# Stores of the split K tiles issued on ScalarE's queue instead of SyncE's

## The chip, the cores and the metric

The kernel runs on the 8 cores of one Trainium2 chip. Every core runs the same program on its own data: a batch (of 2) and a quarter of that batch's 1024 query tokens. No core waits for another. The metric is the device time of one execution in microseconds, which the slowest core sets.

## What is computed

Two blocks, each a cross-attention followed by a feed-forward part, with a layer norm ahead of each part and the input added behind it. The reference, cut to what matters:

```python
x = x + L0_xattn(layernorm(x), ctx)    # q,k,v = linear; softmax(q k^T / sqrt(512)) v; (x + attended) @ Wo.T + bo
x = x + L0_ffn(layernorm(x))           # x + a LoRA mixture: the top 2 of 8 experts, gated by the batch's first token
x = x + L1_xattn(layernorm(x), ctx, ctx, mask)
#   k = split_heads(ctx @ Wk + bk)     # 16 heads of 32, 2048 keys
#   attn = softmax(q k^T / sqrt(32) + mask * -1e9)
x = x + L1_ffn(layernorm(x))           # (gelu((x U1) V1 + b1) U2) V2 + b2
```

x is 2x1024x512, ctx is 2x2048x512, all in float32. The change concerns the K of the second attention (`ctx @ Wk + bk`).

## The kernel before

Each core holds 256 query tokens and works through all 2048 keys of its batch. Three stages follow each other: the first holds block 0, the K, V and Q projections of block 1 and the first scores; the second is the attention of block 1 head by head; the third is the last projection and the feed-forward part. The first stage is where the change lies.

**Split products.** TensorE works on operands that are cut into a high part (rounded) and a low part (what is left), so that a product takes three matmuls. ScalarE makes the high part, VectorE or GpSimd (POOL) the low one by subtraction.

**The order.** `ORDER` is one list of steps, written out by hand, and every engine's program walks it: each takes from a step what is its own. The part of the list that matters here:

- `split 0`, `folded`, `split 1`, then `k(0,0) k(0,1)`, `split 2`, `small`, `k(0,2) k(0,3)`, four `score` steps, `split 3`, `k(1,0)` to `k(1,3)`, four `score` steps, `split 4`, and so on;
- `k(2,2)`, `peak_turn`, `k(2,3)`, `peak`, `exp`, `total`, `part 0`, `k(3,0) k(3,1)`, `part 1`, `k(3,2) k(3,3)`, `attend 0`, `part 2`, `split_ctx 2`, `attend 1`, `part 3`, `split_ctx 3`, `split_w 0`, `attend 2`, `sums`, `split` of the value weights, `attend 3`, `attended`, then `v` and `value` steps.

`split i` turns a loaded 1 MB piece (`stage`) into its two parts; pieces 1 to 4 are the transposed context (`ctxT`), piece 9 is `wv`. `part n` and `split_ctx n` make the two operands of `attend n`, 48 matmuls of block 0's attention.

**A K tile.** `k(n,i)` is a tile of 128 rows of K and 512 keys; there are 16. TensorE computes it with 12 matmuls (line 164, called from `k` in `tensor`) into one of four PSUM banks that a ring of steps shares; step number r of the ring waits until step r-4 has been read out. ScalarE reads the bank, adds the bias and writes the high part (`k_part[0]`, line 566). VectorE then reads bank and high part and writes the low part (`k_part[1]`, line 718), and the bank is free. Both parts, 256 KB each, go to a scratch tensor in DRAM (`scratch_k`, lines 377 to 379); the second stage loads them back by heads. There are four `k_part` slots: ScalarE's line 565 waits for the stores of the tile four before (`k_stored`).

**The queues.** SyncE (SP) has no arithmetic; it issues nearly all transfers, in its program's order. A K tile's stores stand at the place of the tile's step: SP waits for ScalarE and VectorE to be done with the tile, and issues two transfers. The loads of the pieces stand between them: `load_piece(i + 4)` at `split i` (lines 380 to 382), `wv` at `attend 0` behind a wait for the end of `attend 0`. ScalarE's queue carries three small loads at the start and nothing after.

Of the kernel before, what the change touches and what calls it, by code (L numbers as in the profile page):

```python
# [8 lines left out]
F32 = mybir.dt.float32  # L9
# [44 lines left out]
PIECES = ["wk1"] + [("ctxT", n) for n in range(NCH)] + [("ctx", n) for n in (0, 2, 1, 3)] + ["wv1"]  # L54
VALUE_PIECE = PIECES.index("wv1")
SLOTS = 4
# [45 lines left out]
ORDER = block_one_order()  # L102
# [180 lines left out]
def first_stage(nc, d, s, sh, m, sem):  # L283
# [56 lines left out]
    def sync(sp):  # L340
        def wide(w):
            return w.rearrange("(t p) n -> p t n", p=P)

        def load_piece(i):
            slot, what = i % SLOTS, PIECES[i]
            if i >= SLOTS:
                before = PIECES[i - SLOTS]
                if before[0] == "ctx":
                    sp.wait_ge(attend_done, before[1] + 1)
                else:  # L350
                    sp.wait_ge(dve_done, DVE_AT[("split", i - SLOTS)])
                    sp.wait_ge(pool_done, POOL_AT[("split", i - SLOTS)])
            if what[0] == "ctxT":
                src = wide(d["ctxT"])[:, :, what[1] * 512:(what[1] + 1) * 512]
            elif what[0] == "ctx":
                src = wide(d["ctx"])[:, what[1] * CT:(what[1] + 1) * CT, :]
            else:
                src = wide(d[what])
            sp.dma_start(stage[slot][:, :, :], src).then_inc(stage_loaded[slot], 16)

        for t, at, rows in TILES[:QT]:
            sp.dma_start(xs[0:rows, t, :], d["x"][at:at + rows, :]).then_inc(x_loaded[t], 16)
        for k in range(CT):
            sp.dma_start(w_q_v[:, k, :], d["wq0T"][cols(k), :]).then_inc(wq0_loaded[k], 16)
        sp.dma_start(w_k[:, :, :], wide(d["wk0"])).then_inc(wk0_loaded, 16)
        for i in range(SLOTS):
            load_piece(i)
        sp.dma_start(mask_int[:, :], d["mask"].rearrange("(p n) -> p n", p=P)).then_inc(small_loaded, 16)
        for dst, src in ((bv0, "bv0"), (bk1, "bk1"), (bq1, "bq1"), (bv1, "bv1")):
            sp.dma_start(dst[:, :], d[src]).then_inc(small_loaded, 16)  # L370
        for step in ORDER:
            kind = step[0]
            if kind == "k":
                i = K_ORDER.index(step)
                sp.wait_ge(act_done, ACT_AT[step])
                sp.wait_ge(dve_done, DVE_AT[step])
                for half in range(2):
                    sp.dma_start(s["k"][half, step[2], :, step[1] * 512:(step[1] + 1) * 512],
                                 k_part[half][i % K_SLOTS][:, :].bitcast(F32)).then_inc(k_stored[i % K_SLOTS], 16)
            elif kind == "split" and step[1] + SLOTS < len(PIECES):  # L380
                load_piece(step[1] + SLOTS)
                if step[1] == 3:
                    sp.dma_start(bo0[:, :], d["bo0"].partition_broadcast(P)).then_inc(bias0_loaded, 16)
                    sp.dma_start(bo1[:, :], d["bo1"].partition_broadcast(P)).then_inc(bias_loaded, 16)
            elif kind == "attend" and PIECES.index(("ctx", step[1])) + SLOTS < len(PIECES):
                load_piece(PIECES.index(("ctx", step[1])) + SLOTS)
            elif kind == "small":
                for half, src in enumerate((mask_hi[:, :].bitcast(F32), mask_lo[:, :])):
                    sp.wait_ge(dve_done, DVE_AT[step])
                    sp.dma_start(s["mask"][half].rearrange("(p n) -> p n", p=P), src).then_inc(mask_stored, 16)  # L390
            elif step == ("split_ctx", 0):
                sp.wait_ge(ring_done, RING_AT[("folded", CT - 1)] + 1)
                sp.dma_start(w_q_v[:, :, :], wide(d["wv0T"])).then_inc(wv0_loaded, 16)
            elif kind == "peak":
                for dst, src in ((down_w, "downT"), (router, "routerT")):
                    sp.dma_start(dst[:, :, :], wide(d[src])).then_inc(lora_loaded, 16)
                sp.dma_start(up_w[:, :], d["up"]).then_inc(lora_loaded, 16)
            elif step == ("value", CT - 1):
                sp.wait_ge(ring_done, RING_AT[step] + 1)
                sp.dma_start(w_q_v[:, :, :], wide(d["wq1"])).then_inc(wq1_loaded, 16)  # L400
            elif step == ("attend", 1):
                sp.wait_ge(attend_done, 2)
                sp.dma_start(raw_w[1][:, :, :], wide(d["wo0T"])).then_inc(wo0_loaded, 16)
            elif step == ("attend", NCH - 1):
                sp.wait_ge(attend_done, NCH)
                sp.wait_ge(mask_stored, 32)
                for i in range(K_SLOTS):
                    sp.wait_ge(k_stored[i], 32 * len(K_ORDER) // K_SLOTS)
                sp.wait_ge(dve_done, DVE_AT[("split", VALUE_PIECE)])
                sp.wait_ge(pool_done, POOL_AT[("split", VALUE_PIECE)])  # L410
                for head in range(HPQ):
                    sh.load_head(sp, head)
            elif step in (("v", 1, CT - 1), ("v", NCH - 1, CT - 1)):
                sp.wait_ge(ring_done, RING_AT[step] + 1)
                for head in ((6, 7) if step[1] == 1 else (8, 9)):
                    sh.load_head(sp, head)
            elif step == ("out0", QT):
                sp.wait_ge(ring_done, RING_AT[step] + 1)
                for quad in range(QUADS):
                    sh.load_q_rows(sp, quad)  # L420
                sh.load_head(sp, HPQ + 1)
            elif step == ("query1", QUADS - 1):
                for quad in range(QUADS):
                    sp.wait_ge(act_done, ACT_AT[("query1", quad)])
                    sp.wait_ge(dve_done, DVE_AT[("query1", quad)])
                    for head in range(HPQ):
                        sh.load_q(sp, quad, head, [half[head * HD:(head + 1) * HD, quad, :] for half in q_part])
                    if quad == 0:
                        sp.wait_ge(ring_done, RING_AT[step] + 1)
                        sh.load_head(sp, HPQ)  # L430
# [63 lines left out]
    def scalar(act):  # L494
# [3 lines left out]
        act.dma_start(bk0[:, :], d["bk0"]).then_inc(query_loaded, 16)  # L498
        act.wait_ge(const_ready, CONSTS)
        nc.scalar.activation(lexp[:, 0:1], one_cell[:, :], ACT.Exp).then_inc(table_loaded, 1)  # L500
        for step in ORDER:
            kind = step[0]
            if step in RING_AT and increments(step)[0]:
                act.wait_ge(ring_done, RING_AT[step] + 1)
            if kind == "split":
# [1098 lines left out]
```

## Time and profile before

| what | us |
|---|---|
| three runs | 343.83, 344.18, 347.47 (median 344.18) |
| the profiled execution | 347.5 |
| its span on the slowest core (4) | 345.8 |
| spans of cores 0 to 7 | 341.9, 341.5, 340.5, 340.9, 345.8, 345.5, 341.9, 341.4 |
| busy on core 4 | TensorE 327.8, VectorE 223.1, ScalarE 150.3, GpSimd 115.4 |

A span runs from a core's first instruction to its last. The device time holds the slowest span and 1.7 us around it (347.5 - 345.8). In the trace a transfer's row on a queue (`SPq`, `ACTq`) shows how long its issue took, not its movement. `PE` are the matmuls, `PEld` the weight loads beside them. The number in brackets behind a row is how long its engine was idle before it, and what ended that. A name such as `k_part` stands for all its buffers.

### The profile page before, as it was taken

To read this page: it belongs to the slowest core of one execution; us is meant where nothing else is said; L and a number is where in the kernel's file an instruction comes from. 1 tells how busy PE (TensorE), PEld (TensorE's weight loads), DVE (VectorE), ACT (ScalarE), POOL (GpSimd) and SP (SyncE) were. 2 spreads that over 40 slices of the span, in tenths; PEclk is the share of its full clock that TensorE was granted. 3 is DMA by queue.
4 is the path that set the end of the run, shared out by engine and by line. 5 is a ranking of instruction groups with operands and counts; after the bars stand their busy time and mean duration, and the time that the engine had idled before them with its cause. 6 is when DMAs were issued, how large, how long until landed. Compare 5 with 4: busy or idle time off the path is not lost.

```text
span 345.8 us, 6346 instructions; the slowest of 8 cores (340.5 to 345.8 us)
## 1 busy us (share of the span) xinstructions
PE 327.8 (95%) x2401; PEld 258.4 (75%) x2401; DVE 223.1 (65%) x383; ACT 150.3 (43%) x235; POOL 115.4 (33%) x94
## 2 busy tenths in 40 slices
PE   1999997999999889999999999999999999999896
PEld 1888986898899878677888866666666666564695
DVE  5483742988737762723648888887886984785411
ACT  1374313314827351051321144565555565982363
POOL 5030300600670062480400007657756757300400
PEclk9999999999999999999999999999999999999999
DMA  6999999499699359640635117109604990000001
GB/s 162 307 309 300 138 194 276 146 173 203 173 165 204 120 116 224 175 93 0 140 89 130 51 50 168 36 2 230 138 0 121 293 216 14 0 2 2 2 16 46
DMA packets 23214, 45.18 MB, mean 131 GB/s; under 512 B 4618, under 2 KB 7690, under 8 KB 21500
## 3 DMA queue, kind: packets, MB, share of 16 engines
q1 hardware_dynamic: 22892, 44.76, 54.0%
q8 instruction: 20, 0.33, 0.4%
q10 hardware_dynamic: 292, 0.01, 0.1%
q14 instruction: 10, 0.08, 0.1%
HBM read 34.03 MB, written 8.93 MB: 124 GB/s over the span
## 4 chain that ended last, share of the span: by engine, by line
PE 74%; DMA 15%; DVE 5%; ACT 3%; SPq 1%; POOL 1%; issue 1%; DVEq 0%; ACTq 0%
PE ps L164 15%; PE ps L898 13%; PE ps L1083 9%; PE ps L1289 9%; PE ps L1277 8%; PE ps L858 6%; DMA scratch_k<-k_part 5%; DMA stage<-in_ctxT 5%; DMA stage<-in_wv 5%; PE ps L1296 4%; DVE part_max L1217 3%; PE ps L1491 2%; PE ps L1485 2%; PE ps L1455 2%; PE ps L932 2%; ACT ctxT L512 1%
## 5 line engine op out<-in xcount | busy, mean ns | idle before, releaser
L1138 ACT ACTIVATE exps<-ps 128x1024 f32<-128x1024 f32 x64 | 62.9, 1024 | 40.6 <-PE ps L1277 40.6
L1114 POOL TENSOR_TENSOR pair_sum<-exps,exps 128x1024 f32<-128x1024 f32 x24 | 57.2, 2385 | 66.8 <-ACT exps L1138 66.8
L1217 DVE TENSOR_REDUCE part_max<-ps 128x1 f32<-128x512 f32 x96 | 61.3, 681 | 13.7 <-PE ps L1083 13.4
L898 PE MATMUL ps<-w_kv,ctxT 128*128 128x512 f32 x192 | 48.6, 397 | 2.4 <-POOL w_kv L482 2.4
L1083 PE MATMUL ps<-k_aug,q_aug 100*128 100x512 f32 x128 | 48.1, 429 | 0.8 <-DVE part_max L1217 0.7
L164 PE MATMUL ps<-ctxT,w_kv 128*128 128x512 f32 x192 | 45.0, 391 | 0.2 <-POOL ctxT L482 0.2
L898 PEld LDWEIGHTS ps<-w_kv,ctxT 128*128 128x128 f32 x192 | 35.8, 188 | 11.1 <-DVE oT L761 2.6
L1277 PEld LDWEIGHTS ps<-q_aug,k_aug 100*128 100x128 f32 x256 | 36.9, 188 | 6.8 <-issue 2.1
L164 PEld LDWEIGHTS ps<-ctxT,w_kv 128*128 128x128 f32 x192 | 35.6, 188 | 7.7 <-issue 0.4
L1277 PE MATMUL ps<-q_aug,k_aug 100*128 100x256 f32 x256 | 40.5, 286 | 0.0
L1289 PE MATMUL ps<-exps,v_sb 128*32 128x256 f32 x512 | 34.4, 385 | 0.0
L1083 PEld LDWEIGHTS ps<-k_aug,q_aug 100*128 100x128 f32 x128 | 23.0, 188 | 14.9 <-DVE part_max L1217 10.9
L569 ACT ACTIVATE v_sb<-ps 128x512 f32<-128x512 f32 x16 | 9.6, 598 | 48.5 <-PE ps L898 48.5
L164 PE MATMUL ps<-folded,ctxT 128*128 128x258 f32 x192 | 23.8, 283 | 2.1 <-DVE k_part L718 2.1
L566 ACT ACTIVATE k_part<-ps,bk 128x512 fp32r<-128x512 f32 x16 | 10.9, 687 | 34.1 <-PE ps L164 20.9
L164 PEld LDWEIGHTS ps<-folded,ctxT 128*128 128x128 f32 x192 | 23.5, 189 | 2.5 <-DVE k_part L718 2.3
L718 DVE SCALAR_TENSOR_TENSOR k_part<-ps,bk,k_part 128x512 fp32r<-128x512 f32 x16 | 11.7, 739 | 19.1 <-ACT k_part L566 17.9
L766 DVE TENSOR_REDUCE early_max<-ps 128x1 f32<-128x1024 f32 x16 | 19.5, 1224 | 5.2 <-PE ps L1083 5.2
L1289 PEld LDWEIGHTS ps<-exps,v_sb 128*32 128x32 f32 x512 | 13.5, 109 | 12.4 <-issue 5.4
L932 PE MATMUL ps<-exps_high,ctx_high 128*128 128x258 f32 x64 | 18.3, 285 | 0.0
L932 PE MATMUL ps<-exps_high,ctx_low 128*128 128x258 f32 x64 | 18.1, 282 | 0.0
L932 PE MATMUL ps<-exps_low,ctx_high 128*128 128x258 f32 x64 | 18.0, 282 | 0.0
(194 smaller groups left out, 495.7 us busy)
## 6 DMA issues: line engine op xcount, KB each, us to landing
k_aug<-scratch_k SPq DMA_DIRECT2D x48, 256.0 KB
scratch_k<-k_part SPq DMA_DIRECT2D x32, 256.0 KB, 10.1
stage<-in_ctxT SPq DMA_DIRECT2D x4, 1024.0 KB, 17.7
stage<-in_ctx SPq DMA_DIRECT2D x4, 1024.0 KB, 10.7
q_aug<-q_part SPq DMA_DIRECT2D x48, 32.0 KB, 1.9
w_q_v<-in_wq0T SPq DMA_DIRECT2D x4, 256.0 KB, 7.2
w_k<-in_wk SPq DMA_DIRECT2D x1, 1024.0 KB, 11.0
stage<-in_wk SPq DMA_DIRECT2D x1, 1024.0 KB, 14.3
```

What stands on the lines that cost most here:

```text
L164: last = nc.tensor.matmul(out, w, x, start=(k == 0), stop=(k == len(pairs) - 1))
L766: v.tensor_reduce(m.early_max[:, i // 2, i % 2:i % 2 + 1], ps[:, at:at + 2, :].rearrange("p n k -> p (n k)"), AX_X, ALU.max).then_inc(dve_ ...
L858: last = mm(out, w, x, start=(k == 0), stop=(k == len(pairs) - 1))
L898: last = mm(out, w, x, start=(j == 0), stop=(j == len(pairs) - 1))
L932: last = mm(ps[:, c, 0:NT], rows[a][:, k, cols(c)], exps[b][:, k, :], start=(n + k + i == 0), stop=(n == NCH - 1 and k == CT - 1 and i == ...
L1083: return nc.tensor.matmul(out, q_aug[u][:, h, cols(t)], k_aug[(u * HPQ + h) % HEAD_SLOTS][:, n * 512:(n + 1) * 512], start=True, stop=True)
L1114: nc.gpsimd.tensor_tensor(pair_sum[j % 2][:, :, :], probs[2 * j % P_SLOTS][:, :, :], probs[(2 * j + 1) % P_SLOTS][:, :, :], ALU.add).then_ ...
L1138: nc.scalar.activation(probs[g % P_SLOTS][:, :, :].rearrange("p (a b) q -> p a (b q)", a=2), ps[:, at:at + 2, :], ACT.Exp).then_inc(exp_do ...
L1217: v.tensor_reduce(part_max[:, h * QT + t, n:n + 1], ps[:, bank, :], AX_X, ALU.max).then_inc(first_read, 1)
L1277: last = mm(ps[:, SECOND[g % 2] + h // 2, h % 2 * OWN:(h % 2 + 1) * OWN], k_aug[(u * HPQ + h) % HEAD_SLOTS][:, cols(kt)], q_aug[u][:, h, : ...
L1289: last = mm(ps[h * HD:(h + 1) * HD, BOTH, 0:OWN], v_sb[kt // CT][:, kt % CT, (u * HPQ + h) * HD:(u * HPQ + h + 1) * HD], probs[g % P_SLOTS ...
L1296: last = mm(ps[h * HD:(h + 1) * HD, bank, at:at + OWN], ones[:, 0:HD], exps[:, h, :], start=begin, stop=end, skip_group_check=True)
```

## The change

The two stores of each K tile leave SP's program. ScalarE issues them at the head of the step that follows the tile in `ORDER`, behind the same two waits (for its own high part and for VectorE's low part). All 16 tiles are followed by another step, so all 32 transfers move.

```diff
         for step in ORDER:
             kind = step[0]
-            if kind == "k":
-                i = K_ORDER.index(step)
-                sp.wait_ge(act_done, ACT_AT[step])
-                sp.wait_ge(dve_done, DVE_AT[step])
-                for half in range(2):
-                    sp.dma_start(s["k"][half, step[2], :, step[1] * 512:(step[1] + 1) * 512],
-                                 k_part[half][i % K_SLOTS][:, :].bitcast(F32)).then_inc(k_stored[i % K_SLOTS], 16)
-            elif kind == "split" and step[1] + SLOTS < len(PIECES):
+            if kind == "split" and step[1] + SLOTS < len(PIECES):
                 load_piece(step[1] + SLOTS)
...
-        for step in ORDER:
+
+        def store_k(step):
+
+            i = K_ORDER.index(step)
+            act.wait_ge(act_done, ACT_AT[step])
+            act.wait_ge(dve_done, DVE_AT[step])
+            for half in range(2):
+                act.dma_start(s["k"][half, step[2], :, step[1] * 512:(step[1] + 1) * 512],
+                              k_part[half][i % K_SLOTS][:, :].bitcast(F32)).then_inc(k_stored[i % K_SLOTS], 16)
+
+        for i_step, step in enumerate(ORDER):
             kind = step[0]
+            if i_step > 0 and ORDER[i_step - 1][0] == "k":
+                store_k(ORDER[i_step - 1])
```

First place: ScalarE's program from `part 0` to `split_ctx 2`. `k_part_102` to `k_part_105` are the high parts of the four slots, `k_part_106` to `k_part_109` the low parts; `exps_high` is the high part that `part n` makes. Before:

```order
L550 ACTIVATE exps_high_64<-probsT 128x1032 [waits act_done]
L566 ACTIVATE k_part_102<-ps,bk 128x512 [waits k_stored0,ring_done]
L566 ACTIVATE k_part_103<-ps,bk 128x512 [waits k_stored1,ring_done]
L550 ACTIVATE exps_high_65<-probsT 128x1032 [waits act_done]
L566 ACTIVATE k_part_104<-ps,bk 128x512 [waits k_stored2,ring_done]
L566 ACTIVATE k_part_105<-ps,bk 128x512 [waits k_stored3,ring_done]
L550 ACTIVATE exps_high_64<-probsT 128x1032 [waits attend_done,act_done]
L527 ACTIVATE ctx_high_67<-stage_61 128x512 [waits attend_done,stage_loaded2]
```

And with the change:

```order
L555 ACTIVATE exps_high_64<-probsT 128x1032 [waits act_done]
L571 ACTIVATE k_part_102<-ps,bk 128x512 [waits k_stored0,ring_done]
L501 DMA scratch_k<-k_part_102 128x512 [waits dve_done,act_done]
L501 DMA scratch_k<-k_part_106 128x512
L571 ACTIVATE k_part_103<-ps,bk 128x512 [waits k_stored1,ring_done]
L501 DMA scratch_k<-k_part_103 128x512 [waits dve_done,act_done]
L501 DMA scratch_k<-k_part_107 128x512
L555 ACTIVATE exps_high_65<-probsT 128x1032 [waits act_done]
L571 ACTIVATE k_part_104<-ps,bk 128x512 [waits k_stored2,ring_done]
L501 DMA scratch_k<-k_part_104 128x512 [waits dve_done,act_done]
L501 DMA scratch_k<-k_part_108 128x512
```

Behind each of the four K tiles ScalarE now has a wait for VectorE and two issues, and what stood right behind the tile stands behind those.

Second place: SP's program between the `split 2` and `split 4` steps. `stage` loads are pieces of context. Before:

```order
L359 DMA stage_61<-in_ctx 128x4x512 [waits pool_done,dve_done]
L390 DMA scratch_mask<-mask_hi 128x16 [waits dve_done]
L390 DMA scratch_mask<-mask_lo 128x16 [waits dve_done]
L378 DMA scratch_k<-k_part_104 128x512 [waits dve_done,act_done]
L378 DMA scratch_k<-k_part_108 128x512
L378 DMA scratch_k<-k_part_105 128x512 [waits dve_done,act_done]
L378 DMA scratch_k<-k_part_109 128x512
L359 DMA stage_62<-in_ctx 128x4x512 [waits pool_done,dve_done]
```

With the change:

```order
L359 DMA stage_61<-in_ctx 128x4x512 [waits pool_done,dve_done]
L383 DMA scratch_mask<-mask_hi 128x16 [waits dve_done]
L383 DMA scratch_mask<-mask_lo 128x16 [waits dve_done]
L359 DMA stage_62<-in_ctx 128x4x512 [waits pool_done,dve_done]
```

The loads keep their order among themselves, and no store stands between them any more.

## Rows read from the trace of the kernel before

**Rows 1.** Cores: span of each, mean granted TensorE clock

```profile
core 0: 341.9 us, clock 1.000
...
core 2: 340.5 us, clock 0.998
...
core 4: 345.8 us, clock 1.000
```

**Rows 2.** Waits of core 4, 0 to 170 us: total, times, longest

```profile
ACT k_part L566 <- DMA scratch_k<-k_part: 8.8, 2, 5.1
...
ACT w_kv L512 <- DMA stage<-in_wv: 5.2, 1, 5.2
...
PE ps L898 <- POOL w_kv L482: 2.4, 1, 2.4
...
PE ps L164 <- DVE k_part L718: 2.1, 1, 2.1
```

**Rows 3.** TensorE's waits on core 0, the second longest

```profile
PE ps L1083 <- DVE part_max L1217: 0.7, 2, 0.4
```

**Rows 4.** Chain that ended last, core 4: start us, us, what

```profile
39.70 18.81 DMA scratch_k<-k_part
...
102.41 16.19 DMA stage<-in_wv
```

**Rows 5.** Line 378, the stores of K: issue ns, then landing

```profile
L378 SPq DMA_DIRECT2D scratch_k<-k_part x32: 319/426/1280, 30.9 to 98.8; - x32
...
DMA to landing us min/median/max: 3.5/10.1/18.8
```

**Rows 6.** DMA traffic in 40 slices of 1 us, 16 to 56 us

```profile
GB/s 236 305 317 338 326 348 336 342 266 199 151 232 369 369 317 324 348 352 182 129 152 176 115 86 109 121 209 254 365 348 215 43 76 131 133 182 205 223 191 205
```

**Rows 7.** The page's DMA queues: packets, MB, share

```profile
q10 hardware_dynamic: 292, 0.01, 0.1%
```

**Rows 8.** Timeline of SP from 31 us: start, us, queue, line

```profile
30.89 0.82 SPq L378 DMA_DIRECT2D scratch_k<-k_part  x2
```

**Rows 9.** Timeline of ScalarE, 31 to 47 us

```profile
32.31 2.19 ACT L512 ACTIVATE ctxT<-stage 128x512 fp32r<-128x512 f32 x4
```

**Rows 10.** Timeline of VectorE, 31 to 47 us

```profile
32.52 0.75 DVE L718 SCALAR_TENSOR_TENSOR k_part<-ps,bk,k_part 128x512 fp32r<-128x512 f32 x1 [1.70 <-ACT k_part L566]
...
36.80 0.62 DVE L718 SCALAR_TENSOR_TENSOR k_part<-ps,bk,k_part 128x512 fp32r<-128x512 f32 x1
37.95 0.75 DVE L718 SCALAR_TENSOR_TENSOR k_part<-ps,bk,k_part 128x512 fp32r<-128x512 f32 x1 [0.54 <-ACT k_part L566]
```

**Rows 11.** Timeline of TensorE, 31 to 47 us

```profile
36.96 5.91 PE L164 MATMUL ps<-folded,ctxT 128*128 128x258 f32 x48
42.71 4.51 PE L164 MATMUL ps<-ctxT,w_kv 128*128 128x512 f32 x19
```

**Rows 12.** Timeline of ScalarE, 81 to 112 us

```profile
87.47 4.49 ACT L573 ACTIVATE probsT<-probsT 128x1032 f32<-128x1032 f32 x4 [2.02 <-DVE probsT L732]
91.86 1.05 ACT L550 ACTIVATE exps_high<-probsT 128x1032 fp32r<-128x1032 f32 x1
92.82 1.25 ACT L566 ACTIVATE k_part<-ps,bk 128x512 fp32r<-128x512 f32 x2
...
102.48 1.07 ACT L550 ACTIVATE exps_high<-probsT 128x1032 fp32r<-128x1032 f32 x1 [5.11 <-PE ps L932]
```

**Rows 13.** Timeline of VectorE, 81 to 112 us

```profile
85.55 0.75 DVE L718 SCALAR_TENSOR_TENSOR k_part<-ps,bk,k_part 128x512 fp32r<-128x512 f32 x1 [1.16 <-PE ps L917]
...
92.94 1.28 DVE L751 TENSOR_TENSOR exps_low<-probsT,exps_high 128x1032 fp32r<-128x1032 f32 x1 [2.09 <-ACT exps_high L550]
...
104.73 2.49 DVE L739 TENSOR_TENSOR ctx_low<-stage,ctx_high 128x512 fp32r<-128x512 f32 x4
```

**Rows 14.** Timeline of SP, 81 to 112 us

```profile
94.97 4.46 SPq L378 DMA_DIRECT2D scratch_k<-k_part  x8
...
108.14 0.38 SPq L403 DMA_DIRECT2D stage<-in_wo0T  x1
```

## The prediction

> **What bounds the kernel now.** I read the spans of the cores first. Core 4 takes 345.8 us, core 0 341.9, core 2 340.5 [rows 1], all at the full granted clock, on the same program. Something that differs between cores costs the slowest about 4 us. The table of waits names it. On core 4 TensorE waits 2.1 us for VectorE's `k_part` and 2.4 us for POOL's `w_kv` [rows 2]; together 4.5 us. Behind both stands a transfer: ScalarE waits 8.8 us, in two waits, for stores of K, and 5.2 us for the load of `wv` [rows 2]. On core 0 TensorE has neither wait: its second longest, 0.7 us, already belongs to the second stage [rows 3]. The chain of core 4 says the same: a store of K takes 18.81 us and the `wv` load 16.19 us from issue to landing, both on the chain [rows 4], where the median store takes 10.1 and the fastest 3.5 [rows 5].
>
> Why they are slow shows in the traffic by microsecond: loads move at 317 to 369 GB/s (29 to 34 us), then the slices from 35 to 43 us, in which the first stores go, stand at 86 to 182, two at 348 to 365 (44 to 46 us) carry a load again, and the slice from 47 us falls to 43 [rows 6]. One queue works through its transfers in turn, and stores move at a quarter to a half of a load's rate.
>
> So there are two kinds of core: those with DMA waits on TensorE, and those where TensorE is simply full. The change can help only the first kind; whatever it costs ScalarE, it costs on all.
>
> **What it removes.** SP loses 32 issues. They are no bound there: the loads behind them wait for `split` steps, which come later than the K tiles ahead. The two waits for `k_stored` should go: the tiles `k(1,2)` and `k(1,3)` wait for stores that stood behind a load of 1 MB, and those now sit in a queue with stores alone. Core 4 gets back up to 2.1 us of TensorE. The `wv` load no longer stands behind the last eight stores; up to 2.4 us come back there [rows 2].
>
> **What it adds.** On ScalarE, behind each K tile: the wait until VectorE has the low part, and two issues. A pair of issues takes 0.82 us on SP [rows 8]; I take the same on ScalarE. The wait: VectorE starts 0.1 us after ScalarE and takes 0.75 [rows 10]. So a K tile occupies ScalarE 1.7 us longer. ScalarE has the time (150.3 of 345.8 us busy), and where the next K tile's matmuls are awaited anyway this costs nothing. It costs where something else is queued behind the stores. I walked all 16 places; two matter.
>
> *Place A, `k(0,1)` to `score`.* VectorE ends `k(0,1)` at 33.27 [rows 10]; the pair of issues ends at 34.2, so `split 2` starts there and not at 32.31 [rows 9]: 1.9 late. VectorE follows: it reached `k(0,2)` 4.5 us after ScalarE began `split 2` (36.80 - 32.31), so now at 38.7, done 39.3. ScalarE issues that store until 40.2, then makes `k(0,3)` (0.69), and VectorE ends it at 41.8 instead of 38.7 [rows 10]. TensorE meanwhile computes four `score` tiles from 36.96 on, 1.44 each (to 42.71) [rows 11]; the fourth, due at 41.3, needs the bank of `k(0,3)`. **0.5 us lost.**
>
> *Place B, `part 0` to `attend 2`.* Before, ScalarE runs `part 0` at 91.86 and two K tiles behind it without a gap [rows 12]. Now in turn: VectorE, held by `part 0` until 94.22 [rows 13], ends `k(3,0)` where SP issued it, 94.97 [rows 14]; pair to 95.8. `k(3,1)`: ScalarE to 96.5, VectorE to 97.35, pair to 98.25. `part 1` to 99.3, `k(3,2)` to 99.9; VectorE does `part 1` (1.28) and `k(3,2)` to 101.3, pair to 102.2. `k(3,3)`: 102.9, 103.75, pair to 104.65. `part 2` then starts at 104.65 instead of 102.48 [rows 12], 2.17 later, and VectorE's last work for `attend 2` ends at 109.4 instead of 107.22 (104.73 + 2.49) [rows 13]. TensorE wants it at 107.9: `attend 1` ends at 108.14, where SP sends the load that waits for it [rows 14], and the next matmul is issued 0.3 ahead of an end. **1.5 us lost**; of the 2.17, 0.6 was slack.
>
> *Costed at nothing.* `k(2,3)` ahead of `exp`: VectorE ends at 86.3 [rows 13], pair to 87.2, `exp` starts at 87.47 [rows 12] as it waits for VectorE anyway. The cover is 0.3 us; an issue of 1.28 [rows 5] would use it up and cost 0.6. `split 4` and `split_ctx 1` also start some 2 us later, but the `score` and `attend` steps that read them are far behind.
>
> Bounds for the unknown, an issue on ScalarE: the stores' shortest on SP is 0.32, the longest 1.28 [rows 5]. With 0.32 throughout, B is 0.8 shorter over its eight issues and A 0.4: 0.8 us lost in all. With 1.28 throughout B grows by 7 us. I take the 0.82 pair, since the median issue is 0.43.
>
> **The queues.** Before, ScalarE's queue carried 292 packets in all [rows 7]. Now it carries the stores. I assume that both queues are served side by side, so that `wv` passes the store backlog. Stores 3 and 4 of B are issued some 5 us later than before (98.8 was the last [rows 5], now 104.2). If they take 18.8 us, the longest seen, they land at 123, and VectorE's `attended` waits for all of them.
> The Trainium skill (DMA: Bandwidth & Descriptors, Queues, rings and completion order) says that each DMA engine goes round the queue rows that have work, packet by packet; by it `wv` shares with the stores instead of waiting for them, which is the assumption. The same page (Issuing engines are not separate DMA queues) speaks against the change: all issuing engines feed the same 16 DMA engines, and a second one saves issue time only. By that rule the stores stay as slow as rows 6 show and the backlog drains no sooner: the time it gives is that of the second rival if the last stores are as late as the latest before.
>
> **The sum.** TensorE-bound cores lose 0.5 + 1.5 = 2.0. Core 0: 341.9 + 2.0 = 343.9. Core 4: 345.8 + 2.0 - 2.1 - 2.4 = 343.3; if `wv` lands no earlier, the 1.5 of B vanish into the wait for it, and it is 345.8 + 0.5 - 2.1 = 344.2. All cores meet near 344, and with 1.7 around the span this execution would take 345.6 instead of its own 347.5. But the median of the runs is 344.18, 3.3 below the profiled one: its slowest span is about 342.5, that of a core without DMA waits. It is 0.6 above core 0, which I put down to small DMA waits that go as well: 341.9 + 2.0 + 1.7 = **345.6** for the median too.
>
> **Rivals.**
> *The stalls are covered (ends on the other side).* If ScalarE's chain in B is 1.5 us shorter (short issues, or smaller lags between engines than I put down), TensorE-bound cores stay at 341.9 and only the DMA waits go: 341.9 + 1.7 = 343.6. For it: B rests on a chain of ten small steps. Against: each has its row. The point is 107.9 us for the end of `split_ctx 2` on VectorE. Even then core 2's 340.5 + 1.7 = 342.2 is the floor, so over 1% faster needs something no row shows.
> *Late stores stall `attended`.* If the stores of B land at 123 while `attend 3` ends near 121.1 (108.14 and two more of 5.73, the distance to the end of `attend 0` at 102.41 [rows 4, 14], and the 1.5), VectorE waits up to 1.9 us on every core: 345.6 + 1.9 = 347.5. For it: 18.81 was seen [rows 4]. Against: that one stood behind a load; and the median is 10.1 [rows 5]. It decides only if stores take over 17 us.
> *ScalarE is blocked by its queue.* If issues take over 0.66 us on average, as the slow ones on SP, B loses 2 us more, as eight of them stand in the chain: from 347.6 up, 350 at 0.95. Against: the queue holds few stores at a time.
> *It does nothing.* All of it hidden and the waits unchanged: 344.2. Place A alone argues against.
>
> **Chances.** Forecast (344.6 to 346.6) 0.58; stalls covered 0.15; nothing 0.05; late stores 0.12; blocked issues 0.10. The range leaves out about one in ten above and one below: 343.4 to 347.9. One per cent is 3.4 us, about what a measurement of this kernel can tell from no change. Faster by over 1% (under 340.7): 0.03, below the floor. Slower by over 1% (over 347.6): blocked issues and some of the late stores, 0.13. Within: 0.84.
>
> **What would show it.** In the trace after: ScalarE's queue with about 4,400 packets (292 and 32 x 128); no wait of ScalarE for stores of K near 50 to 58 us; TensorE waiting 0.5 us for VectorE's `k_part` near 41 us and 1.5 us for VectorE's `ctx_low` near 108 us, on every core; spans of all cores within 2 us, near 344; pairs of issues of 0.8 us. It is wrong if `part 2` starts before 103, if issues on ScalarE average over 0.6 us, if TensorE waits at `attended`, or if the slowest core still waits for `wv` by more than 1 us.

## The result and the profile after

The change made the kernel slower. Its executions took 350.87, 348.54, 348.77 and 351.38 us, median 349.82, where the kernel before has 344.24 (343.83 to 347.47); the ratio is 1.013 (95% interval 1.008 to 1.018). The prediction was 345.6, with a range up to 347.9: too low by 4.2 us. Ratios in this text leave out executions more than 1.5% above the fastest of the same kernel and those in which one die is over 1% longer than the other at a lower clock. In the profiled execution the spans are no longer those of [rows 1]. This is the view of the cores:

```profile
core 0: 345.7 us, clock 0.999
core 1: 343.4 us, clock 1.000
core 2: 349.1 us, clock 0.990
...
core 4: 346.6 us, clock 0.993
```

Core 1 is where the prediction wanted every core to be (341.5 before and 2.0 more), in part by luck: its start-up was 0.6 us shorter than before. Core 2, which was the fastest in [rows 1] at 340.5, is now the slowest. Its table of waits, and one line each of cores 1 and 4 behind it (total, times, longest):

```profile
PE ps L937 <- DVE ctx_low L744: 3.1, 1, 3.1
...
PE ps L164 <- DVE k_part L723: 0.7, 1, 0.7
```

```profile
PE ps L937 <- DVE ctx_low L744: 1.7, 1, 1.7
```

```profile
PE ps L937 <- DVE ctx_low L744: 3.0, 1, 3.0
```

The wait for `ctx_low` is the one forecast for place B. It stands on all eight cores, at 1.7 to 3.1 us instead of 1.5. TensorE's wait for `w_kv` of [rows 2] is gone everywhere. The chain that ended last on core 2 tells what made place B longer (start, us, what):

```profile
101.13 0.33 ACTq L501
...
101.49 0.46 ACTq L501
...
103.68 0.33 ACTq L501
...
104.03 1.89 ACTq L501
...
106.03 1.08 ACT exps_high L555
...
110.91 8.51 PE ps L937 x48
...
119.86 5.76 PE ps L937 x48
```

L501 is the new issue of a store on ScalarE. An ordinary pair is 0.33 and 0.46. The second issue of the last pair, that of `k(3,3)`, takes 1.89, and `part 2`, `ctx_low` and `attend 2` stand behind it. Then comes what the prediction had no term for: the 48 matmuls of `attend 2` take 8.51 us, those of `attend 3` 5.76. On core 1, which waited only 1.7, they take 6.01:

```profile
107.72 6.01 PE ps L937 x48
114.17 5.76 PE ps L937 x48
```

The windows of core 2 say why (columns: stretch, its length, busy of PE, PEld, DVE, ACT, POOL with counts, granted TensorE clock, DMA share, GB/s):

```profile
106.00:109.00 3.00, 1.76 (x15) 1.56 (x14) 1.87 (x3) 2.98 (x5) 0.00 (x0) 1.00 1.09 109
109.00:112.00 3.00, 1.09 (x5) 1.12 (x6) 3.00 (x5) 3.00 (x6) 0.00 (x0) 0.62 1.00 178
112.00:115.00 3.00, 3.00 (x16) 3.00 (x16) 3.00 (x6) 2.29 (x5) 0.00 (x0) 0.50 0.97 259
115.00:118.00 3.00, 3.00 (x21) 3.00 (x21) 1.73 (x3) 0.04 (x1) 0.00 (x0) 0.74 0.84 268
```

TensorE idled for 3.1 us, and behind that its granted clock fell from 1.00 to 0.50, that is from 2.4 to 1.2 GHz. Core 4 lost its clock in the same place (0.993 in all), and its `attend 2` took 7.51. Cores 3 and 5, which waited 2.9 and 2.7 us, kept it.

The issues explain the waits of all eight cores. With pairs of 0.81 throughout, a core waits 1.7. Core 2 has 1.44 more in its last pair (2.25): 3.1. Core 5 has 0.65 and 0.37 more in its last two: 2.7. Core 0 has 0.39 more, core 7 0.09: 2.1 and 1.8. Core 4 has 0.97 more in its last pair and core 3 0.11 and 0.20 in its last two. Both have a further delay from a place that the prediction costed at nothing, `k(2,3)` ahead of `exp`: there the second issue took 1.63 us on core 4 and 2.15 on core 3, and `part 0` came 0.4 and 0.9 us late, which makes their 3.0 and 2.9. Core 3, ScalarE:

```profile
84.89 2.50 ACTq L501 DMA_DIRECT2D scratch_k<-k_part  x2
87.43 3.93 ACT L578 ACTIVATE probsT<-probsT 128x1032 f32<-128x1032 f32 x4 [3.49 <-DVE probsT L737]
```

So core 2 goes from 340.5 to 349.1 in four pieces. Two rows after the change and the same two before it:

```profile
25.27 1.61 PE L164 MATMUL ps<-q_part,bias_w 128*128 128x258 f32 x12
...
102.07 0.37 SPq L359 DMA_DIRECT2D stage<-in_wv  x1
```

```profile
23.69 1.61 PE L164 MATMUL ps<-q_part,bias_w 128*128 128x258 f32 x12
...
99.26 0.38 SPq L359 DMA_DIRECT2D stage<-in_wv  x1
```

The first is chance: its first matmul on `bias_w` starts at 25.27 and before at 23.69, which is the start-up, ahead of any store; before the change this point lies between 23.7 and 25.2 on the eight cores. From there to the end of `attend 0`, where SP issues the load of `wv`, is place A and what follows it: 102.07 - 25.27 = 76.8 against 99.26 - 23.69 = 75.57, 1.2 more. The wait for `ctx_low` is 3.1, and the slow `attend 2` 8.51 - 6.01 = 2.5. Together 1.6 + 1.2 + 3.1 + 2.5 = 8.4 of the 8.6.

Last the stores themselves on core 2, by their line (issue ns minimum/median/maximum; landing), and the page's queue (the prediction expected about 4,400 packets):

```profile
L501 ACTq DMA_DIRECT2D scratch_k<-k_part x32: 325/340/1891, 31.4 to 104.0; - x32
...
DMA to landing us min/median/max: 4.1/9.0/14.2
```

```profile
q10 hardware_dynamic: 4900, 8.40, 12.5%
```

[Rows 5] are core 4's; like for like, over the eight cores, the median issue is 0.33 to 0.40 us (0.42 to 0.45 before), the median landing 6.9 to 10.1 (7.8 to 11.0) and the longest landing 13.2 to 14.7 (12.5 to 18.8). Core 2 itself, which had 7.8 before, is a little slower. ScalarE's waits for stores fell from 3.1 to 8.8 us on six cores to 2.4, 3.2 and 2.4 on three. The load of `wv` hardly changed: 11.0 to 15.9 us from issue to landing, where it was 8.7 to 16.2. The loss is in what ScalarE does in the meantime.

### The profile page after: what moved, and what is told of

Same layout as the page of the kernel before. It is cut to its first block, busy times and chain, and to the rows that moved or that the text cites. A ratio compares the mean times of both kernels' runs of the same rounds, so it can differ in the third digit from the quotient of the medians.

```text
span 349.1 us, 6346 instructions; the slowest of 8 cores (343.4 to 349.1 us)
## 1 busy us (share of the span) xinstructions
PE 331.8 (95%) x2401; PEld 262.0 (75%) x2401; DVE 224.1 (64%) x383; ACT 150.8 (43%) x235; POOL 114.9 (33%) x94
## 3 DMA queue, kind: packets, MB, share of 16 engines
q10 hardware_dynamic: 4900, 8.40, 12.5%
## 4 chain that ended last, share of the span: by engine, by line
PE 81%; DVE 10%; ACT 2%; ACTq 2%; issue 2%; DMA 1%; POOL 1%; SPq 0%; DVEq 0%
PE ps L164 15%; PE ps L903 12%; PE ps L1088 9%; PE ps L1294 9%; PE ps L1282 8%; PE ps L863 7%; PE ps L937 4%; PE ps L1301 4%; DVE part_max L1222 3%; PE ps L880 3%; PE ps L1496 2%; PE ps L1490 2%; PE ps L1460 2%; ACTq L501 2%; DVE k_part L723 2%; DVE ctxT L702 2%
## 5 line engine op out<-in xcount | busy, mean ns | idle before, releaser
L937 PE MATMUL ps<-exps_high,ctx_high 128*128 128x258 f32 x64 | 19.6, 306 | 3.1 <-DVE ctx_low L744 3.1
L937 PE MATMUL ps<-exps_low,ctx_high 128*128 128x258 f32 x64 | 19.2, 300 | 0.0
L937 PE MATMUL ps<-exps_high,ctx_low 128*128 128x258 f32 x64 | 19.1, 299 | 0.0
```

Source lines behind the costliest of these rows:

```text
L937: last = mm(ps[:, c, 0:NT], rows[a][:, k, cols(c)], exps[b][:, k, :], start=(n + k + i == 0), stop=(n == NCH - 1 and k == CT - 1 and i == ...
```

## The experiments

The runs went to several chips, and each is compared with the kernel before on its own chip. On some of them the granted clock is 0.81 (between its two levels of 1.2 and 2.4 GHz, 0.50 and 1.00) from about 20 to 180 us for every kernel, the one before too, and the times are near 362 us. The Trainium skill (TensorE: Matmul & The Clock Gate, Part 1: The HAM clock gate) tells of a third state, 13/16, that a current limit puts on a whole die under dense matmuls of several cores; the 0.81 agrees, while the full 1.00 that other chips kept under the same kernel does not, nor does that of two cores of a die beside two at 0.81, seen in some executions. What those chips can and cannot tell is said below.

### Is it the wait or the issue? Waits alone

```diff
+            if i_step > 0 and ORDER[i_step - 1][0] == "k":
+                act.wait_ge(dve_done, DVE_AT[ORDER[i_step - 1]])
```

This is the kernel before, with ScalarE only waiting for VectorE behind each K tile. The stores stay on SP.

> The kernel before, stores on SP, and ScalarE only waits for VectorE's low part at the head of the step behind each K tile. It tells the wait from the issue. Worked from the rows of before: four waits of 0.85 us put the end of k(3,3) at 100.2 us, still ahead of part 2 at 102.5. Theory 'ScalarE chain' with the issues as its main part: no wait of TensorE at attend 2, 344 like before. If the waits alone are the cause: a wait of 1 us or more at attend 2 and 346 or more. 'Two queues': 344.

Measured: ratio 1.004 (1.0005 to 1.008). The timeline of ScalarE on core 2 at place B:

```profile
98.11 0.69 ACT L568 ACTIVATE k_part<-ps,bk 128x512 fp32r<-128x512 f32 x1 [1.63 <-DVE k_part L720]
100.67 1.07 ACT L552 ACTIVATE exps_high<-probsT 128x1032 fp32r<-128x1032 f32 x1 [1.87 <-PE ps L934]
```

The waits for VectorE are there, but `part 2` still waits 1.87 us for TensorE, as in [rows 12]; no core waits for `ctx_low`. At place B the waits alone cost nothing, and the four pairs of issues on top of them use up the cover. What makes the whole 0.4% slower, just clear of the noise, was not found. The slowest cores of that execution (346.2 and 344.3) have the DMA waits of the kernel before: 1.9 and 1.7 us for `w_kv`.

### Place B undone

The changed kernel with the stores of `k(3,*)` back on SP:

```diff
-            if i_step > 0 and ORDER[i_step - 1][0] == "k":
+            if i_step > 0 and ORDER[i_step - 1][0] == "k" and ORDER[i_step - 1][1] != 3:
                 store_k(ORDER[i_step - 1])
```

> The changed kernel with the stores of the four last K tiles, k(3,0) to k(3,3), back on SP; the other 24 transfers stay on ScalarE. 'ScalarE chain': TensorE's wait at attend 2 is gone, the k_part wait near 41 us (0.2 to 1.3 us) stays, full clock on all cores, time 344.5 to 346. 'Two queues': three quarters of the stores are still moved, so 347.5 or more.

Measured: ratio 1.002 (0.999 to 1.005), spans of 341.0 to 342.8 on seven cores. No core waits for `ctx_low`. The other 24 transfers are still moved, those of place A among them. So of the 1.3% of the whole change, the stores of the last quarter hold all but 0.2, as far as runs on two chips can be compared. Core 0 of the profiled execution took 346.2: it waited 2.4 us for `k_part` in two pieces at place A, and its clock fell there too:

```profile
40.00:46.00 6.00, 4.48 (x23) 4.18 (x24) 3.96 (x11) 2.30 (x5) 0.00 (x0) 0.69 0.69 200
46.00:52.00 6.00, 6.00 (x23) 4.89 (x22) 4.20 (x6) 1.27 (x3) 1.28 (x1) 0.74 0.86 158
```

### The delay without the stores

The kernel before, with the high part of `part 2` made five times instead of once, each repeat waited for. Nothing is stored by ScalarE. The variant with three times is the same with `range(2)`.

```diff
+                for i in range(4 if n == 2 else 0):
+                    nc.scalar.activation(m.exps_high[n % 2][:, :, :], probsT[:, n * CT:(n + 1) * CT, :], ACT.Copy
+                                         ).then_inc(repeated, 1)
+                    act.wait_ge(repeated, i + 1)
```

> The kernel before with four repeats of the high part of `part 2` on ScalarE, on a chip whose clock is near 1.0. On the slower chip TensorE waited 3.0 us on every core and its clock went from 0.81 to 0.63 in the 6 us behind. Theory (the missing term of the prediction is the clock behind a stall of 3 us and more): wait 3.6 us, granted clock 0.6 to 0.8 in the 6 us behind on most cores, spans 347 to 348, ratio to before 1.013 to 1.02. Rival (only the stall counts): clock 1.0, spans 345, ratio 1.010.

Measured: ratio 1.017 (1.013 to 1.020), 349.67 us against 343.78. Every core waits 3.6 us for `ctx_low`. Cores 1 and 6 keep their clock and take 343.8; the other six lose it and take 345.1 to 347.0. The windows of core 2, then of core 1:

```profile
106.00:109.00 3.00, 0.27 (x1) 0.30 (x2) 3.00 (x6) 3.00 (x6) 0.00 (x0) 0.68 1.06 283
109.00:112.00 3.00, 3.00 (x15) 3.00 (x15) 3.00 (x5) 3.00 (x6) 0.00 (x0) 0.50 0.80 278
```

```profile
109.00:112.00 3.00, 3.00 (x28) 3.00 (x27) 3.00 (x7) 3.00 (x7) 0.00 (x0) 1.00 0.46 162
```

In the same 3 us, both all busy, core 2 gets through 15 matmuls and core 1 through 28. So a stall of TensorE costs its length, and on most cores 1.3 to 3.2 us more; and a delay of ScalarE at this one place is enough to bring it about, with no store involved.

> The same with four repeats: the delay is 4.3 us, so TensorE waits about 3.7 us ahead of attend 2. Theory (the term missing from the prediction is a fall of the clock behind a stall of around 3 us): on all or most cores the granted clock is 0.6 to 0.8 in the stretch behind the stall, attend 2 lasts about 8.5 us and not 5.8, and spans are 341.2 + 3.7 + 2.7 = 347.6, time 350 to 351. Rival (the clock fell on cores 2 and 4 of the changed kernel for another reason, such as its stores): spans 344.9, time 347 to 347.5, attend 2 5.8 us.

> The kernel before, in which ScalarE makes the high part of `part 2` three times instead of once (two repeats of about 1.07 us, each waited for; the result is the same). Nothing of the stores is changed: this is place B's delay by itself. The delay is 2.1 us, of which 0.6 is slack by the prediction. Theory (a stall costs its length, and TensorE's clock falls only behind a longer one): TensorE waits 1.5 us for ctx_low ahead of attend 2 on every core, no core's granted clock falls there, attend 2 lasts 5.7 to 5.8 us as before, spans of undisturbed cores 341.2 + 1.5 = 342.7, time about 1.5 above the kernel before. Rival (every stall here brings the fall of the clock): attend 2 lasts 8 us or more on some cores.

These two ran where the clock is at 0.81. Four repeats: every core waits 3.0 us and not 3.6, as `attend 1` lasts longer and hides more, and behind it the clock of core 2 goes further down, to 0.63 in the stretch from 120 to 126 us; ratio 1.012 (1.010 to 1.014). Two repeats: a wait of 0.8 us on every core, no fall, ratio 1.004 (1.003 to 1.006). A second run of the short dose came out at 0.81 as well (1.004), except that in one execution two cores stood at the full clock: they kept it and took 343.8 and 341.6. So at the full clock the price of a short stall rests on these two and on core 1 of the changed kernel. That a short stall can also take the clock is shown below.

### Filling TensorE's wait

The changed kernel with 8 spare matmuls of 128x128 (ident and ones, into the bank of `sums`, which is written anew later) ahead of `attend 2`:

```diff
+                if n == 2:
+                    wait_bank(("sums",))
+                    for _ in range(FILL):
+                        mm(ps[:, bank(("sums",)), 0:P], ident[:, :], ones[:, :], start=True, stop=True)
```

> The changed kernel, and TensorE does 8 spare matmuls (128x128 of constants, into the bank that sums uses later) between attend 1 and attend 2, about 1.8 us of work inside the wait. The claim under test: on cores where TensorE waits about 3 us at attend 2, its granted clock then falls to about 0.65 to 0.7 and the 48 matmuls behind take 8.5 us instead of 5.75. If the idle stretch causes that: same wait for ctx_low or its rest, clock 1.00 behind it on every core, attend 2 in 5.8 us, slowest span 345 to 346.5, time 346 to 348. If the fall has another cause (power of all cores): clock falls as before, 349 to 350.

Measured: ratio 1.010 (1.005 to 1.015), which is not clear of the 1.013 of the changed kernel on its chip. In the profiled execution no core's clock is below 0.998, `attend 2` takes 6.00 on core 2, and spans are 344.0 to 345.9. This execution alone doesn't show that the fill helps: from the end of `attend 1` to the start of `attend 2` it has 1.6 to 2.5 us on its cores, fill included, and the changed kernel kept its clock over 2.9. The four executions together say more. A fall of the clock at this place brings a core's mean to 0.995 or less (core 0 of the four repeats, with an `attend 2` of 7.33, has 0.995). Of 32 cores, 2 have that with the fill and 12 in the four executions of the changed kernel. So the fill makes the fall rarer and leaves the delay; it is no full cure, as a core with a clock of 1.000 reached 347.4 and one at 0.995 took 348.6.

### Why is an issue sometimes long?

The long issue of core 2 came 2.0 us behind SP's issue of the 1 MB load of `wv`. Here that load waits until ScalarE has done `part 2`:

```diff
+                if step[1] == 0:
+                    sp.wait_ge(act_done, ACT_AT[("part", 2)])
```

> The changed kernel with the load of wv issued behind `part 2`, on a chip whose clock is near 1.0. On the slower chip all pairs of issues of place B took 0.78 us, as the theory has it. Theory: TensorE waits 1.6 to 1.8 us for ctx_low on every core and not 1.7 to 3.1, its clock stays at 1.0 behind it; spans 343 to 344.5 where the load lands in time, plus 1 to 3 us where it does not. Rival: waits up to 3.1 remain.

Measured: 349.02 us, ratio 1.017 (1.012 to 1.021), waits for `ctx_low` of 1.7 to 2.4 us, with a fall of the clock to 0.68 behind one of 2.3 (core 6). The longest issue of the last pair fell from 1.89 to 1.14, but long ones remain. Core 0, ScalarE's timeline and then SP's:

```profile
103.66 1.49 ACTq L503 DMA_DIRECT2D scratch_k<-k_part  x2
105.26 1.07 ACT L557 ACTIVATE exps_high<-probsT 128x1032 fp32r<-128x1032 f32 x1 [2.54 <-issue]
```

```profile
70.37 7.69 SPq L392 DMA_DIRECT2D up_w<-in_up  x1
106.35 0.37 SPq L359 DMA_DIRECT2D stage<-in_wv  x1
```

A pair takes 1.49 although SP issued nothing between 78 and 106 us. A fresh load is not the cause, or not the only one. Nor does a long backlog in ScalarE's own queue fit. The longest issue of the changed kernel, 2.15 us on core 3 at 85.2, came with two of ScalarE's stores still under way and nothing of SP's, whose issues there are

```profile
69.30 4.92 SPq L390 DMA_DIRECT2D up_w<-in_up  x1
100.91 0.37 SPq L359 DMA_DIRECT2D stage<-in_wv  x1
```

and its 19 second issues behind five or more stores under way took at most 0.81. On a chip with the clock at 0.81 the same kernel had one pair of 1.11 at place B, and 31 of 0.81 or 0.82.

> The changed kernel, but SP issues the load of wv only when ScalarE has done `part 2`, so that it is no longer issued 1.5 us ahead of the stores of k(3,3). Theory (the second issue of that pair, 1.89 us on core 2 and 1.30 for the first on core 4, is long because SP has just issued a load of 1 MB): all pairs of place B take 0.8, `part 2` starts at most 2.2 us later than before, TensorE waits 1.6 to 1.8 us for ctx_low on every core, no fall of the clock there, spans 343 to 344. The load starts some 2 to 4 us later, so a wait for w_kv of 1 to 3 us can come back on cores whose stores are slow. Rival (the issue is long because of the stores ahead of it in ScalarE's own queue): pairs of 1.2 to 2.2 us remain, and the wait ahead of attend 2 stays at 1.7 to 3.1.

There the ratio was 1.002 (1.001 to 1.003).

### Undoing one place at a time

The changed kernel once more; the same with the stores of `k(3,3)` behind `part 2`; and the same with those of `k(0,*)` on SP:

```diff
-            if i_step > 0 and ORDER[i_step - 1][0] == "k":
+            if i_step > 0 and ORDER[i_step - 1][0] == "k" and ORDER[i_step - 1] != ("k", 3, 3):
                 store_k(ORDER[i_step - 1])
+            if i_step > 0 and ORDER[i_step - 1] == ("part", 2):
+                store_k(("k", 3, 3))
```

> The changed kernel itself, beside the next three on one chip, so that their differences can be read against it. Where the clock is near 1.0: 348.5 to 350 us, TensorE waits 1.7 to 3.1 us for ctx_low and 0.2 to 1.3 for k_part on all cores, one or more cores with a fall of the clock behind the longer waits.

> The changed kernel with the stores of k(3,3) behind `part 2`, on a chip whose clock is near 1.0 (on the other, with .81 through the first stage, the changed kernel itself was only 1.003 of the kernel before, and this one 1.003). Theory (place B carries most of the loss): TensorE waits under 1 us for ctx_low, place A's waits of 0.2 to 1.5 us for k_part stay, ratio to before 1.003 to 1.009 where the changed kernel has 1.013. Rival (A carries it): 1.012 or more.

> The changed kernel with the stores of k(0,*) on SP, on a chip whose clock is near 1.0: place B alone. In the run before, the two cores that stood at the full clock waited 1.7 and 1.9 us for ctx_low and took 342.1 us (clock .999) and 345.5 (clock .993). Theory (B and the clock behind it carry the loss): waits of 1.7 to 3.1 us on every core, ratio 1.006 to 1.012. Rival (A carries it): ratio under 1.004.

All of them fell on chips with the clock at 0.81, where the changed kernel costs only 1.003 (1.001 to 1.004). With the stores of `k(3,3)` behind `part 2` it is 1.003 in both of two runs (1.001 to 1.006 and 1.002 to 1.004); without place A it is 1.000 (0.999 to 1.001), in both of two. So there place B is free, as TensorE is slow enough to cover it (no core of the changed kernel waits for `ctx_low`), and place A carries the whole small loss. The edit that moves the pair behind `part 2` is no clean test of place B, since the pair then delays `split_ctx 2`: it brings waits for `ctx_low` of 0.3 to 0.8 us that the changed kernel doesn't have there.

For the full clock there are the cores that stood at it in single executions. In the profiled executions of the last kernel there were two each time. They took 342.1 and 345.5 us in the first run, with waits for `ctx_low` of 1.7 and 1.9, and 343.5 and 345.0 in the second, with 1.7 and 2.4. The cores of 345.5 and 345.0 lost their clock behind the wait (core 5 of the first run: its wait and a window; core 1 of the second: a window):

```profile
PE ps L944 <- DVE ctx_low L751: 1.9, 1, 1.9
```

```profile
109.00:112.00 3.00, 3.00 (x16) 3.00 (x15) 3.00 (x6) 2.69 (x6) 0.00 (x0) 0.50 1.05 274
```

```profile
109.00:112.00 3.00, 3.00 (x19) 3.00 (x18) 3.00 (x6) 2.12 (x6) 0.00 (x0) 0.62 1.00 303
```

Over all executions of the second run there are 14 such cores. They took 345.4 us in the mean (342.9 to 348.9), and 12 of them have a mean clock of 0.995 or less; the 24 such cores of the kernel before took 341.5 (339.9 to 343.6), and none has. So at the full clock place B without place A costs a core some 3.9 us, stall and clock together, and a stall of 1.9 us can be enough for the fall.

### Stores on ScalarE, behind its work

If ScalarE's head-of-step issues are the trouble, the stores can stay on its queue and be issued later: each tile's behind ScalarE's own work of the next step, those of `k(3,*)` all behind `k(3,3)`, where ScalarE idles.

```diff
+            if step == ("k", 3, 3):
+                pending.append(step)
+            if pending and increments(step)[0] and (pending[0][1] != 3 or step == ("k", 3, 3)):
+                while pending:
+                    store_k(pending.pop(0))
+            if kind == "k" and step != ("k", 3, 3):
+                pending.append(step)
```

> All 32 stores stay on ScalarE's queue, but behind other work: a K tile's stores stand behind ScalarE's work of the next step, and those of k(3,0) to k(3,3) all behind k(3,3), where ScalarE is idle for 5 us before part 2. Theory 'ScalarE chain' (stores and their wait for VectorE ahead of part 1, part 2 and split_ctx 2 make attend 2 late): TensorE's wait for ctx_low at attend 2 (1.7 to 3.1 us with the change) and its wait for k_part near 41 us go, no core falls below the full clock, the slowest span is 341.5 to 343.5, the time 343 to 345. Rival 'two queues' (stores and loads from two queues slow each other, wherever the stores stand): still 348 or more, loads or k_stored waited for.

> The deferred form once more, since most of its earlier executions were 4 to 5 us longer than the profiled one, on pairs of cores with a granted clock of .988 to .995. Theory (the load of wv lands late beside the eight stores of k(3,*), and TensorE stalls ahead of v with its clock lost behind it): a core at 345 us or more shows a wait of TensorE of 3 us or more for w_kv near 118 us and a granted clock under 0.9 behind it. Rival (the wait is for VectorE's `attended`, which waits for the stores themselves): the wait of that core ends with VectorE's oT.

Measured: 1.007 (1.003 to 1.012) in the first run and 1.002 (0.999 to 1.004) in the second. No core waits for `ctx_low` in either profile, and the best profiled execution has spans of 340.5 to 342.7. But these ratios flatter the form. In the first run nine of ten executions took 348.1 to 350.6, and the ratio leaves out four of them; in the second it leaves out three of ten, at 349.1 to 352.2. The second profile shows what happens to them (core 3: its wait, its chain, its windows):

```profile
PE ps L909 <- POOL w_kv L475: 3.0, 1, 3.0
```

```profile
99.67 16.75 DMA stage<-in_wv
```

```profile
118.00:121.00 3.00, 0.72 (x2) 0.66 (x3) 2.34 (x6) 2.26 (x7) 2.28 (x3) 0.84 0.03 11
121.00:124.00 3.00, 3.00 (x10) 2.33 (x9) 2.65 (x3) 1.87 (x4) 2.81 (x3) 0.59 0.53 137
```

The load of `wv` takes 16.75 us beside the eight stores, as long as before the change (16.19, [rows 4]), TensorE stalls 3.0 us, and its clock falls. Four of these stores were therefore moved to SP's queue, behind that load:

```diff
+                if step[1] == 0:
+                    for late in (("k", 3, 2), ("k", 3, 3)):
...
+                            sp.dma_start(s["k"][half, late[2], :, late[1] * 512:(late[1] + 1) * 512],
```

> The deferred form, but the stores of k(3,2) and k(3,3) go on SP's queue right behind the load of wv, and those of k(3,0) and k(3,1) alone on ScalarE's behind k(3,2)'s work. Theory (in the deferred form the load of wv lands late on some cores, since eight stores of K go ahead of it or beside it, and TensorE then stalls ahead of v and loses its clock): the load lands sooner, spans 340.5 to 342.5 on all cores in most runs, time 343 to 344.5. Rival (the load is late for another reason): cores at 345 to 348 with a clock of .988 to .995 remain, median 347 or more.

> The deferred form with the stores of k(3,2) and k(3,3) on SP's queue behind the load of wv, on a chip whose clock is near 1.0 (in the run before, the granted clock was .81 through the whole first stage of every kernel, so that no wait reached TensorE). Theory: the load of wv goes ahead of half the stores, spans 340.5 to 342.5 on all cores in most runs, median 343.5 to 345. Rival (the stores are slow by themselves, and VectorE's `attended` now waits for them): cores at 345 to 348 as in the deferred form, median 347 or more.

Measured: 343.89 us against 343.78, ratio 1.000 (0.998 to 1.002), as on a chip with the clock at 0.81 (362.03 against 362.07). The load lands in 12.1 us on core 0 and 8.7 on core 4, no core waits for `w_kv`, and none of the 80 cores of its ten executions at the full clock has a mean clock of 0.995 or less. Core 0 instead waits for a store, by its chain:

```profile
105.08 14.53 DMA scratch_k<-k_part
```

The 4.5 us of core 4 in [rows 2] are gone, and it gains nothing in the median, because the median execution of the kernel before hardly has them. No version tried is faster than the kernel before.

## Why the prediction was wrong

- **Where the time goes: right in the main.** Place A and place B cost on every core, and core 4 has its two DMA waits no more. Three of eight cores still waited once for a store of K (2.4, 3.2 and 2.4 us on ScalarE). But `k(2,3)` ahead of `exp`, "costed at nothing", cost 0.9 and 0.4 us on cores 3 and 4.
- **Place A, 0.5 us: too small.** By the wait for `k_part` it is 0.2 to 1.3 (3.2 in two pieces on one core of another run); by the distance on core 2 1.2, and all stores but those of place B cost 0.2% or 0.8 us (interval -0.3 to 1.8).
- **Place B, "1.5 us lost; of the 2.17, 0.6 was slack": this step failed.** It has all four pairs of issues at 0.82, and the core with only such pairs waits 1.7. One issue of 1.89 made it 3.1. The prediction had [rows 5] with 1.28 as the longest on SP, but used it only for a chain in which every issue is long (7 us). A single long issue was not priced at place B. It is the likely case: the slowest of eight cores is the one with a long issue where others wait, and for it a median of 0.43 is the wrong figure. The size was on record ahead of the change, on another core than the one read, core 5:

```profile
L378 SPq DMA_DIRECT2D scratch_k<-k_part x32: 319/453/1957, 30.8 to 98.7; - x32
```

- **"TensorE-bound cores lose 0.5 + 1.5 = 2.0": a term is missing.** The stall itself was the only cost counted. At 3 us TensorE's clock fell on two of eight cores (0.50 and 0.62 over 3 us), 2.5 us more on the slowest. Idling alone does the same (the repeats, 3.6 us), and a fill that keeps TensorE busy makes the fall rarer (2 of 32 cores and not 12). The Trainium skill (TensorE: Matmul & The Clock Gate, Part 1: The HAM clock gate) has the rule: the clock is throttled by default and released by activity, and idling throttles it again. The trace agrees, with 1.00, 0.62 and 0.50 in the windows above. The prediction says nothing of it; its rows had the full clock [rows 1] over waits of 2.1 and 2.4 us on core 4 [rows 2].
- **"All cores meet near 344": wrong for the same reason.** They spread over 343.4 to 349.1. Everything that varies by core, also the start-up (1.6 us on core 2), goes into the metric by its worst case.
- **"The `wv` load no longer stands behind the last eight stores; up to 2.4 us come back": wrong in its reason.** On core 4 the load takes 15.6 us where it took 16.2 [rows 4], and beside eight stores it can take 16.75. TensorE's wait is gone because place B's stall now stands ahead of it and TensorE comes later, the case that the sum has as "if `wv` lands no earlier". So the assumption that the load passes the backlog has no support here.
- **The rivals.** No core of the changed kernel stalled at `attended` for more than 0.3 us. "ScalarE is blocked by its queue" was asked for an average issue over 0.66 us and got a median of 0.34; it took one pair in the wrong place. In its mechanism this rival is what hit core 2, whose eight issues in B average 0.59 and not 0.41.
- **A reading.** In [rows 6] the low slices run from 34 to 42 us, and the slice from 42 stands at 209. Nothing in the sum hangs on it.

With core 2's own figures, the sum would have been 342.5 (slowest span before) + 1.2 + 3.1 + 2.5 = 349.3 and 1.7 around it, 351.0, for an execution in which the clock falls on the slowest core; without a fall and with a wait of 2.9, 348.3. The four executions lie at 348.5 to 351.4.

## What to carry to other kernels

An issue on a compute engine's queue is not a fixed 0.4 us: what is queued behind it takes its tail, and with eight cores the tail is what one measures. Read the longest issue on every core of the trace, and put such issues where the engine idles, not at the head of the step that others wait for. Price a stall of the bounding engine with what follows it: look at the granted clock behind the longest idle stretch that the trace already has, and where a change makes a new one of 2 to 3 us, count the work behind it at the lower clock too, at least as a second case.

## What the runs showed of the hardware

- TensorE's clock falls behind a stall, but its length alone doesn't decide: waits of 2.7 and 2.9 us left it at 1.00 on cores 5 and 3, while in other runs one of 2.4 brought it to 0.62 and one of 1.9 to 0.50, and one of 3.6 left it alone on two cores of eight. Behind 3.6 us it fell on 30 of 32 cores in four executions.
- Chips differ. On some the granted clock is 0.81 through the first stage, the time is 362 us and not 344, and the same change costs 0.3% and not 1.3%, since the slower TensorE hides ScalarE's delays.
- Of a pair of stores issued on ScalarE, the first takes 0.33 us in 127 of the 128 pairs of the changed kernel's trace, and the second 0.46 or, now and then, 0.6 to 2.15. The cause is open: taking the load on SP away left issues of 1.14 us at place B, and 2.15 us was seen with two stores under way.
